# Reading the reservoir states of twelve tiles beside attention, and keeping them, in place of reading them beside the last bodies

## What was changed

The reservoir reads (r = 0) of tiles 0 to 11 are done in bodies 12 to 23, one tile in each: two pieces on TensorE after steps 3 and 4 (with the fillers there left out, and those after steps 8 to 10 moved to another bank), the mean and the squares on ScalarE in steps 5 and 7, the root on GpSimd, and the scaled product on VectorE in step 9 (15 in every fourth body), kept in a new buffer `reads`. In bodies 25 to 27 the readouts of these tiles leave out their r = 0 pieces; a 512-column filler stands where the first one was, and GpSimd's two operations take one column in place of two. `read_one` moves up in the file and can write to bank 7 (`MISC`). Declarations are cut from the diff.

```diff
             return pair * 2 * P + late * P
+
+        def early_tile(i):
+            return i - EARLY if EARLY <= i < 2 * EARLY else None
+
+        def marks(j, r):
+            return j + 1 if j < EARLY else EARLY + 2 * (j - EARLY) + r + 1
+
+        def to_gelu(j, e):
+            return reads[:, j, :, :] if j < EARLY else r_pre[:, e, :, :]
 
...
             gate_scale(AHEAD - 2)
+            def early_root(j, n):
+                pool.wait_ge(early_squared, j + 1)
+                pool.wait_ge(lo_ready, n + 2)
+                num = early_num[:, j % 2, :]
+                g.tensor_tensor(num[:, 2:3], num[:, 1:2], r_eps[:, 0:1], ALU.add).then_inc(early_var, 1)
+                pool.wait_ge(early_var, j + 1)
+                if j > 1:
+                    pool.wait_ge(early_scaled, j - 1)
+                g.tensor_tensor(num[:, 3:4], num[:, 2:3], minus_half[:, :], ALU.pow).then_inc(early_dev, 1)
+
             for i in range(FIRST_DECAY):
                 for p in range(STEPS):
                     tiles_at(work, p, i + AHEAD)
+                    if p == (12 if over_border(i + AHEAD) else 8) and early_tile(i) is not None:
+                        early_root(early_tile(i), i * STEPS + p)
 
...
                     j = n - 1
-                    pool.wait_ge(r_squared, 2 * j + 2)
-                    g.tensor_tensor(r_var[:, :], r_ss[:, 1 - e, :], r_eps[:, :], ALU.add).then_inc(r_var_ready, 1)
+                    kinds = slice(1 if j < EARLY else 0, 2)
+                    pool.wait_ge(r_squared, marks(j, 1))
+                    pool.wait_ge(r_dev_ready, j + FREE)
+                    g.tensor_tensor(r_var[:, kinds], r_ss[:, 1 - e, kinds], r_eps[:, kinds], ALU.add).then_inc(r_var_ready, 1)
                     pool.wait_ge(r_var_ready, j + 1)
                     pool.wait_ge(readout_scaled, j - 1 + TWO_FREE)
-                    g.tensor_tensor(r_dev[:, 1 - e, :], r_var[:, :], minus_half[:, :].to_broadcast([P, 2]), ALU.pow
+                    g.tensor_tensor(r_dev[:, 1 - e, kinds], r_var[:, kinds], minus_half[:, :].to_broadcast([P, 2])[:, kinds], ALU.pow
                                     ).then_inc(r_dev_ready, 1)
...
 
+            def early_mean_of(j):
+                act.wait_ge(early_read, 2 * j + 2)
+                if j > 1:
+                    act.wait_ge(early_squared, j - 1)
+                a_.activation(early_num[:, j % 2, 0:1], MISC[:, 3 * P:3 * P + 1], ACT.Copy).then_inc(early_mean, 1)
+
+            def early_spread_of(j):
+                num = early_num[:, j % 2, :]
+                act.wait_ge(early_mean, j + 1)
+                if j > 1:
+                    act.wait_ge(early_var, j - 1)
+                pairs = MISC[:, 0:NH * P].rearrange("p (m n) -> p m n", m=NH)
+                a_.activation(reads[:, j, :, :], pairs, ACT.Square, bias=num[:, 0:1], accum_out=num[:, 1:2]
+                              ).then_inc(early_squared, 1)
+
             for i in range(FIRST_DECAY):
                 for t in range(STEPS):
                     scan(t, i, i % REGIONS)
                     move_states(t, i - 1)
+                    if t == 5 and early_tile(i) is not None:
+                        early_mean_of(early_tile(i))
+                    if t == 7 and early_tile(i) is not None:
+                        early_spread_of(early_tile(i))
                     if (t, i) == (1, 0):
...
                     act.wait_ge(h2_ready, j - 1 + TWO_FREE)
-                    a_.activation(r_act[:, e, :, :], r_pre[:, e, :, :], ACT.Gelu).then_inc(r_gelu, 1)
+                    a_.activation(r_act[:, e, :, :], to_gelu(j, e), ACT.Gelu).then_inc(r_gelu, 1)
 
                 def mean_of(j, r, e):
-                    act.wait_ge(read_piece, j * 4 + 2 * r + 2 + EIGHT_FREE)
+                    act.wait_ge(read_piece, 2 * marks(j, r) + EIGHT_FREE)
                     a_.activation(r_mean[:, e, r:r + 1], PS[:, read_banks(j, e) + r, 3 * P:3 * P + 1], ACT.Copy).then_inc(r_mean_ready, 1)
 
                 def spread_of(j, r, e):
-                    act.wait_ge(r_mean_ready, 2 * j + r + 1)
+                    act.wait_ge(r_mean_ready, marks(j, r))
                     if j > 1:
                         act.wait_ge(r_var_ready, j - 1)
                     pairs = PS[:, read_banks(j, e) + r, 0:NH * P].rearrange("p (m n) -> p m n", m=NH)
                     a_.activation(r_sq, pairs, ACT.Square, bias=r_mean[:, e, r:r + 1], accum_out=r_ss[:, e, r:r + 1]
                                   ).then_inc(r_squared, 1)
 
-                if 1 in active and u == 0:
+                if 1 in active and u == 0 and n - 1 >= EARLY:
                     spread_of(n - 1, 0, 1 - e)
                 if 1 in active and u == 1:
                     mean_of(n - 1, 1, 1 - e)
                     spread_of(n - 1, 1, 1 - e)
                 if 2 in active and u == 2:
                     gelu(n - 2)
-                if 0 in active and u == 3:
+                if 0 in active and u == 3 and n >= EARLY:
                     mean_of(n, 0, e)
...
             low_part(AHEAD - 1, 2)
+            def early_scale(j):
+                dve.wait_ge(early_dev, j + 1)
+                v.scalar_tensor_tensor(reads[:, j, 0, :], MISC[:, 2 * P:3 * P], early_num[:, j % 2, 3:4], ro_row[:, :], ALU.mult, ALU.add
+                                       ).then_inc(early_scaled, 1)
+
             for i in range(FIRST_DECAY):
...
                     input_rows(t, i)
+                    if t == (15 if over_border(i + AHEAD) else 9) and early_tile(i) is not None:
+                        early_scale(early_tile(i))
                     softplus_first(t, i)
                     softplus(t, i)
 
             def scale_reads(j, r, e):
                 dve.wait_ge(r_dev_ready, j + 1 + FREE)
                 dve.wait_ge(r_gelu, j - 1 + TWO_FREE)
-                return v.scalar_tensor_tensor(r_pre[:, e, r, :], PS[:, read_banks(j, e) + r, 2 * P:3 * P],
+                return v.scalar_tensor_tensor(to_gelu(j, e)[:, r, :], PS[:, read_banks(j, e) + r, 2 * P:3 * P],
                                               r_dev[:, e, r:r + 1], ro_row[:, :], ALU.mult, ALU.add)
...
                     blend(n - 2, e)
-                if 1 in active and u == 3 and not alone:
+                if 1 in active and u == 3 and not alone and n - 1 >= EARLY:
                     scale_reads(n - 1, 0, 1 - e)
...
                     pe.wait_ge(gate_raw, j)
+                early = early_tile(j - AHEAD + 1)
+                if early is not None:
+                    pe.wait_ge(early_squared, early + 1)
+                    if not over_border(j + 1):
+                        pe.wait_ge(early_scaled, early + 1)
                 t_.transpose(MISC[:, 0:P], x_hat[:, :], ident[:, :]).then_inc(hat_turned, 1)
...
                     drive(drive_of(i), 1)
+                    return
+                if early_tile(i) is not None and t in (3, 4):
+                    return
+                if early_tile(i) is not None and t in (8, 9, 10):
+                    for n in range(2 if i % REGIONS < 2 and t < 10 else 4):
+                        t_.matmul(PS[:, (t + 1) % 2, 0:245], ident16[:, :], ballast[:, 0:245], start=False, stop=False,
+                                  skip_group_check=True)
                     return
...
                     pad(X[0], 430)
+
+            def read_one(r, m, j, e, beside=False):
+                bank = MISC if beside else PS[:, read_banks(j, e) + r, :]
+                if r == 0:
+                    src = sums(m, j)
+                elif j < FULL:
+                    src = ssm[:, m, j // B + 1, (j % B) * P:(j % B) * P + P]
+                else:
+                    at = last_quarter(j)
+                    src = ssm[:, m, NQ, at:at + P]
+                if m == 0:
+                    t_.transpose(bank[:, 0:P], src, ident[:, :])
+                one = t_.matmul(bank[:, NH * P:NH * P + P + 1], src, ro_pair[:, m, :], start=m == 0, stop=m == NH - 1, skip_group_check=True)
+                if m == 1:
+                    one = t_.transpose(bank[:, P:2 * P], src, ident[:, :])
+                one.then_inc(early_read if beside else read_piece, 1)
+
+            def read_early(j, m):
+                if m == 0:
+                    pe.wait_ge(sigma_ready, rows_for(j))
+                    pe.wait_ge(gate_raw, EARLY + j + AHEAD - 1)
+                    pe.wait_ge(drive_taken, B)
+                    pe.wait_ge(early_scaled, j)
+                read_one(0, m, j, 0, beside=True)
 
...
                     pads(t, i)
+                    if t in (3, 4) and early_tile(i) is not None:
+                        read_early(early_tile(i), t - 3)
                     tiles_at(work, t, i + AHEAD)
...
                     read_one(0, 0, n, e)
-                if 0 in active and u == 2:
+                if 0 in active and u == 2 and n >= EARLY:
                     read_one(0, 1, n, e)
```

More of the change, by code:

```diff
@@ L42 @@
 STACK = 3
+EARLY = 12
 PV = C + 2
@@ L173, in build @@
         keep_halves = sb("keep_halves", [P, P])
```

(13 more changed lines are left out.)

## What the kernel has to compute

```python
# x: (8, 512, 64, 2): 8 sequences of 512 steps
h = tok_attention(x)                       # four attentions of 8-wide heads over 512 keys -> (8, 512, 128)
x_norm = LN(layernorm(h)) 
xin = x_norm @ W_in.T                      # H = 256
# reservoir, serial over 512 steps
new = 0.95 * tanh(xin[t] + prev @ W_res.T) + 0.05 * prev
# state space model, serial over 512 steps
s = A_bar[t] * s + B_bar[t]
readout(s) = gelu(LN(s over 256) @ W_ro.T + b_ro)
gate = sigmoid(layernorm(h) @ W_gate.T + b_gate)
h = h + readout(reservoir_states) * gate + readout(ssm_states) * (1 - gate)
out = h + ffn(layernorm(h))                # the last layernorm of each tile ends its readout
```

## Baseline

| | |
|---|---|
| device time, median of 3 | 593.71 us (593.39 to 597.16) |
| the profiled execution's own time | 593.23 us |
| its span | 591.4 us, 28970 instructions |
| TensorE (PE) busy | 558.3 us, 94% |
| VectorE (DVE) busy | 513.6 us, 87% |
| ScalarE (ACT) busy | 449.1 us, 76% |
| GpSimd (POOL) busy | 209.7 us, 35% |
| chain that ended last | PE 65%, POOL 20%, DVE 7%, issue 4%, ACT 2% |

### Its profile

The page is one execution under the profiler, slowest core; times in us unless marked ns, Lnnn a source line. Parts: engine busy times, 40 slices in busy tenths (PEclk is TensorE's granted clock), DMA queues, the critical chain, the costliest instruction groups (busy, mean ns, idle before and its releaser), DMA issues.

```text
span 591.4 us, 28970 instructions
## 1 busy us (share of the span) xinstructions
PE 558.3 (94%) x11369; PEld 458.2 (77%) x11369; DVE 513.6 (87%) x2277; ACT 449.1 (76%) x2303; POOL 209.7 (35%) x442
## 2 busy tenths in 40 slices
PE   6899998999999999999999999999999999999972
PEld 2555554888888888888888887888898888998862
DVE  6799998899888888988999999999678888889975
ACT  4678986777788878878877787778678677777764
POOL 2458684111011101111110111011100799898886
PEclk8999999999999999999999999999999999999998
DMA  6000000000000000000000000000000300000001
GB/s 227 2 2 1 2 2 1 4 4 3 4 4 4 4 4 3 3 4 4 4 3 4 4 3 3 4 4 4 4 3 3 78 17 20 17 21 16 20 16 32
DMA packets 8632, 8.34 MB, mean 14 GB/s; under 512 B 944, under 2 KB 7088, under 8 KB 8496
## 3 DMA queue, kind: packets, MB, share of 16 engines
q1 hardware_dynamic: 8208, 5.51, 3.3%
q10 hardware_dynamic: 288, 0.99, 0.6%
HBM read 3.35 MB, written 2.10 MB: 9 GB/s over the span
## 4 chain that ended last, share of the span: by engine, by line
PE 65%; POOL 20%; DVE 7%; issue 4%; ACT 2%; DMA 1%; POOLq 0%; SPq 0%; ACTq 0%; DVEq 0%
PE PS L1695 21%; PE PS L1745 14%; POOL r_dev L607 4%; PE PS L1716 4%; PE PS L1706 3%; POOL ln_small L617 3%; DVE top L1097 3%; PE PS L1654 3%; PE PS L1644 2%; PE PS L1645 2%; PE PS L1582 2%; PE PS L1619 2%; PE PS L1710 2%; PE PS L1702 2%; POOL k L630 2%
## 5 line engine op out<-in xcount | busy, mean ns | idle before, releaser
L749 ACT ACTIVATE y<-PS 128x16 f16<-128x16 f32 x512 | 93.8, 183 | 100.7 <-PE PS L1710 93.0
L1745 PE MATMUL PS<-ballast,ident 128*128 128x440 f16 (+7 forms) x614 | 135.8, 295 | 0.0
L1695 PE MATMUL PS<-y_lo,res_hi 128*128 128x8 f16 x2048 | 127.6, 168 | 3.3 <-DVE y_lo L1222 1.9
L1695 PE MATMUL PS<-y,res_hi 128*128 128x8 f16 x2048 | 127.4, 168 | 0.8 <-ACT y L749 0.7
L1695 PEld LDWEIGHTS PS<-y,res_hi 128*128 128x128 f16 x2048 | 96.3, 96 | 39.3 <-ACT y L749 19.2
L1222 DVE TENSOR_TENSOR y_lo<-y_body,y 128x16 f16<-128x16 f32 x496 | 90.5, 182 | 41.3 <-ACT y_body L752 33.6
L1695 PE MATMUL PS<-y,res_lo 128*128 128x8 f16 x2048 | 123.4, 166 | 0.0
L523 POOL TENSOR_TENSOR small<-small,minus_half 128x2 f32<-128x2 f32 x32 | 25.7, 804 | 252.8 <-DVE y_lo L1222 251.4
L754 ACT ACTIVATE kp<-PS 128x16 f32<-128x16 f32 x512 | 98.5, 192 | 0.0
L1695 PEld LDWEIGHTS PS<-y_lo,res_hi 128*128 128x128 f16 x2048 | 86.3, 96 | 6.6 <-DVE y_lo L1222 4.7
L752 ACT ACTIVATE y_body<-PS 128x16 f32<-128x16 f32 x496 | 88.5, 178 | 0.0
(11 more groups left out here) (255 smaller groups left out, 1494.4 us busy)
## 6 DMA issues: line engine op xcount, KB each, us to landing
ys<-in_x SPq DMA_DIRECT2D x8, 256.0 KB, 8.3
out<-gate_all SPq DMA_DIRECT2D x24, 64.0 KB, 1.5
mats<-in_mats ACTq DMA_DIRECT2D x1, 709.0 KB, 5.3
last<-h_all SPq DMA_DIRECT2D x4, 128.0 KB, 2.7
last<-gate_all SPq DMA_DIRECT2D x4, 128.0 KB, 2.5
out<-last SPq DMA_DIRECT2D x16, 32.0 KB, 1.9
rows<-in_rows ACTq DMA_DIRECT2D x1, 257.5 KB, 7.5
wall<-in_wall SPq DMA_DIRECT2D x1, 256.0 KB, 5.1
```

Source lines behind the costliest of these rows:

```text
L749: a_.activation(y16[:, :].rearrange("p (m b) -> p m b", m=NH), pre, ACT.Tanh, scale=back).then_inc(y16_ready, 1)
L1695: t_.matmul(dst[:, m, :], wts[:, k, m * P:m * P + P], st[:, k * B:k * B + B], start=False, stop=False, skip_group_check=True)
L1745: t_.matmul(at[:, 0:size], ident16[:, :], ballast[:, 0:size], start=False, stop=True, skip_group_check=True)
```

## Expected

The prediction took the 512-step recurrence as one chain that bounds both changed stretches. A gain of 4 to 4.5 us in the readouts and an equal cost beside attention cancel: 593.5 us, range 589 to 598.

## Timing with the edit

The kernel now needs 2.8% more time.

The changed kernel takes 610.38 us (median, 607.98 to 613.00) against 593.69 us before: a ratio of 1.028, 95% interval 1.0246 to 1.0314. It is slower by 17 us, far outside the forecast range of 589 to 598 us.

The account below looks back on a forecast made before the run.

Parts of the forecast that it names:

- the twelve reads beside attention: Cost in bodies 12 to 23: the added reads lengthen the chain about 0.35 us a body, 4 to 4.5 us in all.
- step 3: After step 3 of bodies 12 to 23: a 0.36 us TensorE piece replacing 0.2 us of fillers adds 0.17 us.
- Step 4: After step 4 of bodies 12 to 23: the piece adds 0.17 us in bodies with a fill, nothing in the others.
- VectorE's scaled product: The scaling read on VectorE beside attention: it overfills its slot by under 0.1 us.
- ScalarE's and GpSimd's new operations: Operations added beside attention in bodies 12 to 23: they fit in idle time, at no cost.
- the gain of 4 to 4.5 us in the readouts: Bodies 25 to 27: fewer TensorE pieces and less GpSimd work save 0.3 us for each of twelve readouts, more in first four.
- The rival I named: Late mean, square, power and scaling hold VectorE and transposition: 0.5 us more in each of twelve bodies, 600 us; slower-by-over-1% chance 0.08.

## Looking back

### Why the prediction was wrong

**The main cause.** The kernel became 17 us slower (593.69 to 610.38 us) mostly because TensorE's clock fell to its lower level in the readouts. Taking the reservoir reads out of bodies 25 to 27 left TensorE busy 90% of body 25, against 94% before, and from about 476 to 527 us the granted clock was 0.50. Bodies 26 to 28 took 60.4 us in place of 51.8. The proof is a kernel with the whole change and fillers of zeros where the reads had been: the clock was back at 0.985 to 0.996 and the time at 598.7 us, 11.7 us less. Its complement, the reads taken out with nothing added anywhere, had the clock at 0.924 to 0.952 and took 598 to 609 us; with the fillers it took 593.64 us. With the twelve early reads added and all late ones kept, three of four executions had the clock at 0.988 to 0.996 and took 598.5 to 599.6 us; the fourth, at 0.968 and 605.90 us, is unexplained. What in TensorE's work the clock answers to stays open: the kernel before had stretches as thin as the one before the fall (3.46 of 4.14 us busy) and kept 1.00. Open too is body 30, 1.3 us longer in the changed kernel with a clock of 0.84: with the fillers it was 1.6 us longer, so the missing reads are not shown to be its cause.

**The second cause, forecast rightly in kind and nearly in size.** The other 5 us are the twelve reads beside attention. I had expected 4 to 4.5 us, about 0.35 us a body, from a TensorE piece of 0.36 us in a slot that held fillers of 0.2 us. Bodies 12 to 23 took 168.90 us in place of 163.90, in the changed kernel and in one where the late reads had been kept, 0.42 us for each of twelve bodies. The term was too small at step 3: about 0.3 us (1.12 to 1.17 against 0.85) in place of 0.17. Between the last matmul of the step and the read lay 0.18 us, where a filler had followed after 0.02. The read has four waits of its own ahead of it, which are the likely reason; they were not taken away by themselves. Step 4, where I had counted 0.17 us in bodies with a fill (the product of the inputs for the next body) and nothing in the others, cost 0.15 to 0.28 us in six bodies (0.99 and 1.11 to 1.12 against 0.84) and nothing in the other six (0.84). VectorE's scaled product, for which I had allowed 0.1 us, shows at most as 0.02 to 0.03 us in steps 8 and 9 of three bodies. ScalarE's and GpSimd's new operations were free.

**The step that failed: the gain of 4 to 4.5 us in the readouts.** I took shorter steps to be a gain at an unchanged clock. I had read that the step was set by work on TensorE (0.36 us a read) and shortened it, with a filler for one of the two pieces of a read and nothing for the other, without asking what this would do to the clock. In place of the gain, bodies 25 to 28 took 7.5 us more. The only place with a gain is body 25, 1.11 us shorter for four readouts, 0.28 us each, with the clock still full. In body 26, still at full clock, one step shrank from 1.08 to 0.89 us and the next grew from 1.11 to 1.52, because VectorE waited 0.60 us (0.19 before) for GpSimd to finish the tile. There GpSimd's work (20% of the chain that ended last in the whole profile before) set the pace, and a shorter TensorE part turned into a pause of 0.53 us of TensorE. With the reads gone and TensorE filled up to its former length, the other engines' savings were worth 1.0 us in bodies 25 to 28. What the shorter TensorE part is worth over all twelve readouts at full clock stays open: without fillers the clock did not hold long enough to show it, and with them TensorE's part is as long as before.

**The rival I named did not happen.** The new sequence of mean, square, power and scaled product was not late: from step 5 on, each step of bodies 12 to 23 is within 0.03 us of the one before the change, and nothing is left of the 0.5 us a body that this way to 600 us needed. The true way to the slower side, the clock, was absent from the forecast, though the kernel before carried its sign: the readouts had fillers for the first four tiles and the last ones, and I took a clock of 1.00 there for a constant.

### What to carry to other kernels

Where a kernel fills TensorE's pauses on purpose, its useful matmuls are filler too. When you move some away, put fillers of the same length in their place first; then take those out one by one, looking at the granted clock each time, in several executions, as the place and length of a fall differ between them. The busy share of the stretch is a warning (90% in place of 94% here) and no more. A slot that is already full beside a fast chain charges the moved work in full, plus the waits in front of it.

### What the runs showed of the hardware

- The clock fell with no long pause on TensorE. The longest pause of the 30 us before the fall was 0.53 us in the changed kernel, and 0.43 us in the one with the reads only removed, where the kernel before pauses as long and keeps 1.00. It then stayed low through 51 us in which the record has TensorE busy almost without a break. The Trainium skill, "TensorE: Matmul & The Clock Gate", "HAM oscillation — how this bites in real kernels", tells of a clock that falls while TensorE waits for DMA between groups of matmuls; the falls here came without such a wait.
- The busy share of a short stretch did not tell a fall: 3.67 of 4.14 us with the same matmuls came before a fall in one kernel and before nearly 20 more us at 1.00 in another, and 3.46 of 4.14 us in the kernel before had no fall behind it.
- At a mean clock of 0.50 a body of 16 steps (27) took 19.4 us in place of 17.6, and at 0.60 one with all its reads (28) took 22.8 us in place of 17.0: not twice as long, as the chain also runs through ScalarE, VectorE and GpSimd.
- Matmuls of zeros held the clock in bodies 25 to 28 as the reads had done: 1.00 in each, and a mean of 0.985 to 0.996.
- The kernel before loses some of the clock too, now and then: two of its 18 executions beside the experiments had clocks of 0.982 and 0.983 and took 598.88 and 595.69 us, against a median of 593.26 us.
